# Attention rows with wider steps in the output chain, and the row maxima turned in a bank of their own

## The chip, the cores and the metric

One Trainium2 chip, one core of it. The metric is the device time of one execution in microseconds; the kernel before is given as the median of three runs. A profiled execution of it is read beside that.

## The reference, cut to what matters

The program is one layer on 8 sequences ("rows" from here on) of 512 tokens with 128 features: a Mamba-2 mixer with a residual and a layer norm, then attention with 16 heads of 8, a projection, a layer norm, and a mixture of 8 experts of which each token takes 2, then two more layer norms. The part that this case is about:

```
q, k, v = split(x @ w_qkv);  scores = q @ k.T / sqrt(8), causal
attn = softmax(scores);  o = (attn @ v) @ w_o
h = layernorm(x + o) * g1 + b1
probs = softmax(h @ wg);  the two largest of 8, their weights, top-2 experts
```

For a stable softmax the kernel needs the maximum of each query's scores before it can exponentiate them. It computes the scores twice: once to take the maxima, and once more, turned, with the maximum already subtracted by three extra rows of the operands.

## The kernel before, in words

After the Mamba stage the eight rows go through attention one after the other, on five in-order engines: TensorE (PE), VectorE (DVE), ScalarE (ACT), GpSimd (POOL) and SyncE (SP, which issues most DMAs). The order of each engine's work is a list written out ahead by `schedule(b)`. A row has 44 steps (`NEXP`). In step s, in this order: unit s of the exponentials of row b (PE: scores, ACT: exp); the units of the maxima of row b+1 that are due (44 units over steps 0 to 35, `MAX_DONE_AT`; PE makes the scores, DVE reduces them); the products with v that are due (`PV_LAG` steps after their exponentials); then the placed operations of `PLACES`; then the pieces of the routing chain (`CHAIN_AT`); then the scatters (`SCATTER_AT`; from 44 on they fall in the next row). Row 7 has no maxima to make, and 25 planning pieces on DVE instead.

The placed operations with index 0 and the name "last ..." belong to row b-1, whose output is finished under row b: ACT copies the sums of the last head group (`copy last pv`), PE turns them (`last heads`), DVE divides (`last divide`), PE turns the whole output (`out`), ACT copies it, PE multiplies by w_o (`wo`), DVE adds the residual and takes the statistics (`residual`), POOL makes the reciprocal deviation (`rstd`), DVE normalises, POOL applies gain and bias (`gain`, which ends with `h_ready`), PE turns h, ACT copies, PE makes the logits. The chain (`choose`, 21 pieces, each waiting for the one before) picks the experts and the slots; `ranks` is a small set of matmuls before its piece 14. `copy pv`, `heads`, `divide` with index 0 to 2 are row b's own head groups.

The maxima of row b+1, 128 queries by 64, have to be turned (`max rows`: one PE transpose of `mx`, L2018), split in three bf16 parts (`split max`: four DVE operations, L1687 to L1694) and copied by three DMAs into the operand of row b+1 (`store_max`, L1199). PE waits for those DMAs in unit 0 of the next row (`mrows`).

PSUM has eight banks: 0 to 3 for the scores of the maxima (`S_BANKS` = 4, so PE is at most four units ahead of DVE), 4 and 5 for those of the exponentials (PE at most two units ahead of ACT), 6 for the products with v, 7 (`MISC`) for everything else. `heads`, `out`, `wo`, `turn h`, `logits`, `ranks` and `max rows` all write bank 7 and hand it on to each other by waits.

On SP, row 6's h is copied (`copy_h`, L1205) once `h_ready` counts 7; behind that in the same queue stand the fills of the slots, the loads of the expert weights w1 (L1353) and the loads of the expert tiles. When the rows are over, `after()` lays out 78 expert tiles by "beats", and the output chain of row 7 among the first of them (`TAIL`), with the late scatters of row 6.

## Time and profile before

| | us |
|---|---|
| median of 3 runs (lowest, highest) | 933.89 (933.51, 935.15) |
| the profiled execution's own time | 929.62 |
| its span (first to last instruction) | 927.9 |
| PE busy | 727.5 (78%) |
| DVE busy | 642.9 (69%) |
| ACT busy | 482.8 (52%) |
| POOL busy | 415.9 (45%) |

The eight rows take some 356 us of the span, from 342.0 to the first expert tile near 698. A busy share is an average over stages with different limits; what a moved step is worth has to be read from the row that it is moved in. Times in the rows below are counted from the start of the span.

### The profile page before, as it was taken

The numbers are of one execution on the slowest core, as the hardware profiler recorded it, in microseconds if no ns is written. First come the engines' busy times: TensorE is split into PE (matmuls) and PEld (weight loads), VectorE is DVE, ScalarE is ACT, GpSimd is POOL, SyncE is SP. The second block draws the span as 40 slices with busy tenths as digits, with TensorE's granted clock in tenths as the row PEclk, the third lists the DMA queues.
The fourth block names the chain that finished last, engine by engine and source line by source line (L and its number), as shares of the span: only waits on it lengthen the run. The fifth ranks groups of instructions, "written<-read, shape, count | busy, mean of one in ns | idle before, by whom it ended". The sixth has DMA issues, their size and how long they took to land. (4 is left out here: it accounts for less than half of the span.)

```text
span 927.9 us, 18408 instructions
## 1 busy us (share of the span) xinstructions
PE 727.5 (78%) x5462; PEld 489.3 (53%) x5462; DVE 642.9 (69%) x1580; ACT 482.8 (52%) x999; POOL 415.9 (45%) x526
## 2 busy tenths in 40 slices
PE   5888778887446659998989888989778898999600
PEld 3655555655324334454544444544337897999500
DVE  4788889898535557686969586969533576557753
ACT  3555564655132335656655555666654464566524
POOL 1244233444221122246353535363514668767863
PEclk8899999999777868999999999999989999999955
DMA  2000011000056641225252523220152222325341
GB/s 46 18 29 27 31 40 41 23 29 18 35 167 194 215 156 51 78 75 150 76 157 67 125 72 111 71 76 24 38 165 57 74 60 80 91 62 157 116 116 46
DMA packets 80719, 75.76 MB, mean 82 GB/s; under 512 B 15687, under 2 KB 65203, under 8 KB 80622
## 3 DMA queue, kind: packets, MB, share of 16 engines
q1 hardware_dynamic: 74934, 62.45, 23.6%
q0 software_dynamic: 4608, 8.60, 2.7%
q10 hardware_dynamic: 1080, 3.54, 1.1%
q8 instruction: 46, 0.75, 0.3%
q14 instruction: 51, 0.42, 0.1%
HBM read 44.49 MB, written 25.25 MB: 75 GB/s over the span
## 5 line engine op out<-in xcount | busy, mean ns | idle before, releaser
L1538 ACT ACTIVATE pb<-psB 128x512 f32<-128x512 f32 (+1 forms) x352 | 192.0, 559 | 155.1 <-PE psB L2033 130.8
L1675 DVE TENSOR_REDUCE mx<-psB 128x1 f32<-128x384 f32 (+3 forms) x352 | 209.6, 636 | 76.9 <-PE psB L2013 76.3
L2011 PE MATMUL psB<-kx,qx 72*128 72x384 bf16 (+3 forms) x512 | 134.7, 310 | 14.4 <-DMA kx<-k_parts 9.8
L2033 PE MATMUL psB<-qx,kx 75*128 75x256 bf16 (+3 forms) x512 | 129.4, 308 | 19.9 <-DMA qx<-mparts 15.7
L1495 POOL TENSOR_SCALAR_AFFINE_SELECT pb<-pb 128x512 f32<-128x512 f32 x112 | 71.1, 639 | 132.1 <-ACT pb L1538 131.2
L2013 PE MATMUL psB<-hide,ident 128*128 128x128 bf16 x512 | 102.0, 225 | 0.0
L2052 PE MATMUL psB<-pb,vx 128*32 128x512 f32 (+3 forms) x1024 | 96.9, 452 | 0.5 <-POOL pb L1495 0.5
L2158 PE MATMUL psB<-hT_e,w1t 128*128 128x128 f32 x624 | 85.0, 280 | 14.8 <-issue 7.7
L1464 POOL DMA_INDIRECT results<-y_e,hin x78 | 78.4, 1006 | 39.1 <-ACT y_e L1577 19.3
L2033 PEld LDWEIGHTS psB<-qx,kx 75*128 75x128 bf16 x512 | 45.6, 100 | 89.7 <-ACT pb L1538 54.6
L291 POOL TENSOR_TENSOR ra<-upto,a 128x512 f32<-128x512 f32 x32 | 33.4, 1055 | 120.9 <-DVE a L541 120.9
L2158 PEld LDWEIGHTS psB<-hT_e,w1t 128*128 128x128 f32 x624 | 77.0, 194 | 17.3 <-issue 15.0
L2176 PE MATMUL psB<-w2s,gT 128*128 x624 | 84.2, 279 | 1.4 <-ACT gT L1573 1.4
L1457 POOL DMA_INDIRECT slots<-pay,idx x64 | 63.9, 998 | 44.1 <-issue 42.0
L1856 DVE TENSOR_TENSOR pre<-psB,biases 128x512 f32<-128x512 f32 x78 | 53.7, 688 | 42.4 <-PE psB L2158 38.0
L2176 PEld LDWEIGHTS psB<-w2s,gT 128*128 128x128 f32 x624 | 77.6, 196 | 2.0 <-issue 2.0
L2011 PEld LDWEIGHTS psB<-kx,qx 72*128 72x128 bf16 x512 | 51.6, 101 | 33.8 <-DMA kx<-k_parts 10.7
L2013 PEld LDWEIGHTS psB<-hide,ident 128*128 128x128 bf16 x512 | 52.0, 102 | 23.0 <-issue 7.6
L1573 ACT ACTIVATE gT<-pre 128x512 f32<-128x512 f32 x78 | 48.9, 626 | 20.8 <-DVE pre L1856 18.1
L507 DVE SCALAR_TENSOR_TENSOR acc<-psA,cw,acc 128x509 f32<-128x509 f32 (+2 forms) x72 | 53.6, 745 | 4.4 <-ACT acc L374 2.7
L1568 ACT ACTIVATE hT_e<-psB 128x128 f32<-128x128 f32 x78 | 21.4, 274 | 50.8 <-PE psB L2151 46.0
L206 PEld LDWEIGHTS psA<-xdt,mm 128*128 128x128 f32 x256 | 32.2, 191 | 16.2 <-issue 10.1
(238 smaller groups left out, 1345.2 us busy)
## 6 DMA issues: line engine op xcount, KB each, us to landing
qx<-q_parts SPq DMA_DIRECT2D x84, 96.0 KB
kx<-k_parts SPq DMA_DIRECT2D x72, 96.0 KB
hin<-slots SPq DMA_DIRECT2D x78, 65.0 KB, 1.8
ys<-results SPq DMA_DIRECT2D x16, 256.0 KB, 3.6
q_parts<-qpart SPq DMA_DIRECT2D x8, 384.0 KB, 3.8
k_parts<-kpart SPq DMA_DIRECT2D x8, 384.0 KB, 4.3
kx<-k_parts ACTq DMA_DIRECT2D x24, 96.0 KB
xin<-in_L_attn_X SPq DMA_DIRECT2D x8, 256.0 KB
```

What stands on the lines that cost most here:

```text
L1457: nc.gpsimd.indirect_dma_start(out=slots, out_offset=bass.IndirectOffsetOnAxis(ap=idx[q][:, k, t:t + 1], axis=0), in_=pay[k][q][:, t, :], ...
L1464: nc.gpsimd.indirect_dma_start(out=results, out_offset=bass.IndirectOffsetOnAxis(ap=hin[j % RING][:, D:D + 1].bitcast(U32), axis=0), in_=y ...
L1495: nc.gpsimd.affine_select(out=pb[step % PBUF][:, :, 0:P], in_=pb[step % PBUF][:, :, 0:P], compare_op=ALU.is_ge, fill=0.0, base=0, pattern= ...
L1538: nc.scalar.activation(pb[step % PBUF][:, h0:h0 + heads, 0:width], src, ACT.Exp).then_inc(exp_ready, 2 if u == NEXP - 1 else 1)
L1675: nc.vector.tensor_reduce(mx[:, h0:h0 + heads, qt], ps[:, S_BANK + u % banks, 0:heads * width].rearrange("p (h n) -> p h n", n=width), AX. ...
L1856: nc.vector.tensor_tensor(pre[j % 2][:, :, :], ps[:, UP_BANK + j % 2, :].rearrange("p (c n) -> p c n", c=FC), flat[:, bass.ds(at + D, FC)] ...
L2011: nc.tensor.matmul(out, qx[q][0:QK_ROWS, h0 + j, qt * P:(qt + 1) * P], kx[q][0:QK_ROWS, h0 + j, 0:width], start=True, stop=False)
L2013: ins = nc.tensor.matmul(out[:, qt * P:width], ident16[:, :], hide[:, :], start=False, stop=True)
L2033: ins = nc.tensor.matmul(out, kx[q][0:MAX_ROWS, 4 * g + h0 + j, kt * P:(kt + 1) * P], qx[q][0:MAX_ROWS, 4 * g + h0 + j, kt * P:SEQ], start ...
L2052: ins = nc.tensor.matmul(ps[32 * j:32 * (j + 1), PV_BANK, kt * P:SEQ], vx[q][:, kt, 4 * g + j, :], pb[step % PBUF][:, j, 0:width], start=( ...
L2158: ins = nc.tensor.matmul(ps[:, UP_BANK + j % 2, c * P:(c + 1) * P], w1t[j % 4][:, c * P:(c + 1) * P], hTe[j % 2][:, :], start=True, stop=True)
L2176: ins = nc.tensor.matmul(ps[:, y_bank(j), 0:D], gT[j % 2][:, c, :], w2s[:, bass.ds(at + c * D, D)], start=(c == 0), stop=(c == FC - 1))
```

## The change

The output chain of the row ahead gets more steps between its parts; `max rows` and `split max` go one step earlier, and the transpose of the maxima goes to bank 3, which is one of the four banks of the maxima, after the last maximum is made. With that, `max rows` no longer waits for `divide 1` and for piece 16 of the chain, and `heads 2` no longer waits for `split max` but for that piece. The first maximum in bank 3 of the next row waits until the turned maxima have been read. The chain's first 14 pieces move from steps 23 to 29 to steps 27 to 33, the other seven from 33 to 36 to 36 to 40, and the scatters from 37 to 47 to 41 to 51.

```diff
-PLACES = [("copy last pv", 0, 5), ("last heads", GROUPS - 1, 6), ("last divide", GROUPS - 1, 7), ("out", 0, 8), ("copy out", 0, 9),
-          ("spread v", 0, 10), ("wo", 0, 10), ("residual", 0, 11), ("rstd", 0, 12), ("normalise", 0, 14), ("gain", 0, 15),
-          ("copy pv", 0, 16), ("heads", 0, 17), ("divide", 0, 18), ("turn h", 0, 20), ("copy h", 0, 21), ("logits", 0, 22),
-          ("copy pv", 1, 27), ("heads", 1, 28), ("divide", 1, 29), ("gate", 0, 31), ("ranks", 0, 32),
-          ("max rows", 0, 38), ("copy pv", 2, 38), ("split max", 0, 39), ("heads", 2, 41), ("divide", 2, 42)]
-CHAIN_AT = [23 + i // 2 for i in range(14)] + [33, 33, 34, 34, 35, 35, 36]
-SCATTER_AT = [37, 38, 40, 41, 43, 44, 46, 47]
+PLACES = [("copy last pv", 0, 5), ("last heads", GROUPS - 1, 8), ("last divide", GROUPS - 1, 9), ("out", 0, 11), ("copy out", 0, 12),
+          ("spread v", 0, 10), ("wo", 0, 14), ("residual", 0, 15), ("rstd", 0, 16), ("normalise", 0, 18), ("gain", 0, 19),
+          ("copy pv", 0, 16), ("heads", 0, 18), ("divide", 0, 19), ("turn h", 0, 23), ("copy h", 0, 24), ("logits", 0, 26),
+          ("copy pv", 1, 27), ("heads", 1, 29), ("divide", 1, 30), ("gate", 0, 34), ("ranks", 0, 35),
+          ("max rows", 0, 37), ("copy pv", 2, 38), ("split max", 0, 38), ("heads", 2, 41), ("divide", 2, 42)]
+CHAIN_AT = [27 + i // 2 for i in range(14)] + [36, 36, 37, 37, 39, 39, 40]
+SCATTER_AT = [41, 42, 43, 45, 46, 48, 49, 51]
...
+        ROWS_BANK = S_BANK + 3
...
-                src = ps[0:TILES * AH, MISC, 0:P]
+                src = ps[0:TILES * AH, ROWS_BANK, 0:P]
...
+                if S_BANK + u == ROWS_BANK and it * 2 + p > 0:
+                    pe.wait_ge(mpart_ready, row(4, -2))
...
-                nc.tensor.transpose(ps[0:TILES * AH, MISC, 0:P], mx[:, :, :].rearrange("p h t -> p (h t)"),
+                nc.tensor.transpose(ps[0:TILES * AH, ROWS_BANK, 0:P], mx[:, :, :].rearrange("p h t -> p (h t)"),
...
                     elif what == "max rows" and not last:
-                        pe.wait_ge(otok_ready, row(2 * GROUPS, 2 * 2))
-                        if not first:
-                            pe.wait_ge(chosen, before(CHAIN, MOVED))
                         max_rows(after)
...
-                        elif n == 2 and not last:
-                            pe.wait_ge(mpart_ready, after(4, 2))
-                        elif n == 2:
+                        elif n == 2 and not first:
                             pe.wait_ge(chosen, before(CHAIN, MOVED))
```

## Rows read from the trace of the kernel before

**Rows 1.** Stretches: rows 0, 2, 4, 7; length, then busy time (instructions) by engine
```profile
core 0: us, PE busy (x) PEld busy (x) DVE busy (x) ACT busy (x) POOL busy (x), PEclk, DMA share, GB/s
341.96:383.64 41.68, 39.73 (x310) 19.80 (x310) 28.68 (x54) 25.08 (x47) 9.79 (x16) 0.87 0.17 52
...
428.11:472.63 44.52, 40.70 (x367) 21.37 (x367) 34.60 (x90) 26.64 (x53) 22.64 (x30) 1.00 0.39 115
...
517.42:565.37 47.95, 41.85 (x366) 22.47 (x367) 34.78 (x90) 26.63 (x53) 22.50 (x30) 0.96 0.40 97
...
654.38:697.96 43.58, 34.62 (x295) 16.43 (x296) 16.98 (x65) 24.89 (x52) 15.96 (x18) 0.92 0.34 107
```

**Rows 2.** Waits within row 2: who waited for whom, total, times, longest
```profile
PE psB L2033 <- DMA qx<-mparts: 3.1, 2, 1.6
...
PEld psB L2066 <- DVE otok L1704: 0.8, 1, 0.8
```

**Rows 3.** Timeline of PE in row 2: start, busy, line, operation, count
```profile
436.19 1.06 PE L2052 MATMUL psB<-pb,vx 128*32 128x512 f32 x8
437.19 0.65 PE L2066 MATMUL psB<-ident_c,otok 128*128 128x128 f32 x4
...
443.89 0.34 PE L2033 MATMUL psB<-qx,kx 75*128 75x384 bf16 x1
...
467.58 0.27 PE L2018 MATMUL psB<-ident_c,mx 128*64 128x128 f32 x1 [0.39 <-DVE den_r L1782]
...
472.63 0.39 PE L2033 MATMUL psB<-qx,kx 75*128 75x512 bf16 x1 [1.57 <-DMA qx<-mparts]
```

**Rows 4.** Timeline of DVE in row 2
```profile
441.60 0.68 DVE L1711 TENSOR_TENSOR r_c<-psB,r_c 128x512 f32<-128x512 f32 x1
...
445.45 1.29 DVE L1727 TENSOR_SCALAR r_c<-r_c,mv_c,rstd_c 128x128 f32<-128x128 f32 x4
...
453.88 0.56 DVE L1675 TENSOR_REDUCE mx<-psB 128x1 f32<-128x384 f32 x1 [0.98 <-PE psB L2013]
...
455.26 0.69 DVE L1675 TENSOR_REDUCE mx<-psB 128x1 f32<-128x512 f32 x1 [0.50 <-PE psB L2013]
...
456.19 0.68 DVE L1675 TENSOR_REDUCE mx<-psB 128x1 f32<-128x512 f32 x1
...
458.63 0.68 DVE L1675 TENSOR_REDUCE mx<-psB 128x4 f32<-128x512 f32 x1
...
460.37 0.63 DVE L1751 TENSOR_TENSOR sel<-key,kmax 128x32 f32<-128x32 f32 x1
...
466.05 1.28 DVE L1675 TENSOR_REDUCE mx<-psB 128x1 f32<-128x512 f32 x2
...
467.89 0.28 DVE L1687 TENSOR_SCALAR mparts<-psB 64x128 bf16<-64x128 f32 x1
```

**Rows 5.** Timeline of DVE in row 4
```profile
533.67 0.69 DVE L1711 TENSOR_TENSOR r_c<-psB,r_c 128x512 f32<-128x512 f32 x1 [2.68 <-DMA r_c<-x_rows]
```

**Rows 6.** Timeline of SP in row 7: start and time of the issues
```profile
674.05 0.65 SPq L1205 DMA_DIRECT2D pay<-pay  x1
...
685.66 4.15 SPq L1353 DMA_DIRECT2D w1s<-in_L_ffn_w  x8
```

**Rows 7.** Timeline of PE, end of row 7 and expert stage
```profile
695.42 0.33 PE L2151 MATMUL psB<-ident_c,hin 128*128 128x128 f32 x1 [0.95 <-DMA hin<-slots]
...
727.69 0.57 PE L2158 MATMUL psB<-hT_e,w1t 128*128 128x128 f32 x3 [3.20 <-POOL w1t L1218]
```

**Rows 8.** Stretches around the start of row 0; the number behind POOL's is the granted clock
```profile
336.00:342.00 6.00, 0.43 (x2) 0.20 (x2) 1.07 (x4) 0.00 (x0) 0.36 (x1) 0.50 0.53 186
342.00:353.00 11.00, 11.00 (x50) 5.46 (x50) 6.89 (x11) 4.95 (x9) 1.28 (x2) 0.50 0.10 26
```

**Rows 9.** Timeline of POOL: in row 2, then in the expert stage
```profile
460.32 0.63 POOL L1495 TENSOR_SCALAR_AFFINE_SELECT pb<-pb 128x512 f32<-128x512 f32 x1 [3.46 <-ACT pb L1538]
...
711.21 0.97 POOL L1457 DMA_INDIRECT slots<-pay,idx  x1 [0.30 <-issue]
...
724.12 1.28 POOL L1441 TENSOR_TENSOR r_c<-r_c,g1b 128x512 f32<-128x512 f32 x1
```

## The prediction, made blind

> **What bounds the kernel now.** I first cut the span into rows, by the first exponential unit of each. Rows 1, 2, 3, 5 and 6 are alike (44.4 to 44.8 us; row 2 stands for them), row 0 is shorter, row 4 is 3.4 longer, and row 7 is of another kind [rows 1]. In row 2 PE is busy 40.7 of 44.5 and DVE 34.6: neither is full on average, so the order inside the row decides.
>
> Then the waits of row 2 [rows 2]. They have to be read with care. The turning of the output seems to wait 0.8 us for the divide; but the product with v just before it begins at 436.19 and drives PE for 1.0, and the turning starts at its end, 437.19 [rows 3]. That wait is only the weight path standing behind busy columns, and the same 0.8 before `heads 2` is of this kind. Taking those waits away frees nothing. The wait for the maxima's DMA is real: PE stands still 1.57 before unit 0 of the next row [rows 3].
>
> So the end of a row is a chain: last maximum on DVE, transpose on PE, split on DVE, three DMAs, unit 0 of the next row. The last two maxima end at 467.33, the transpose starts at 467.58, the split at 467.89, the next row at 472.63 [rows 3, 4]: 4.74 from split to row. The transpose does not wait for the chain or the bank that the change frees it from; it waits for the last maximum. And DVE has no idle time from 455.26 on [rows 4]: from there the row's length is DVE's queue. What the change does to that queue decides.
>
> **The steady row, step by step** (times from the row's start, 428.11 in row 2).
>
> Up to the residual. PE reaches step 15 at 15.78 [rows 3]. Taken away ahead of it: PE's waits for two ACT copies, some 0.4 and 0.3 as I read the gaps of its timeline. Added: the copy in step 5 now stands before the exponential that frees the bank of unit 8, and PE, no longer delayed by the copy itself, meets it there (about 0.6, a copy's length); and `last divide` in step 9 stands on DVE behind a maximum whose scores PE has just made, while `out` comes two steps later (about 0.35). I take these as equal: step 15 at 15.6. Bounds: 14.9 if neither new wait shows, 16.0 if both are longer. The residual stands behind step 15's maximum (0.7 until its scores are there, 0.6 for it): it starts at 16.9, against 13.5 (441.60) before. Row 4 is a test of that case already: there the residual started at 16.25 because its DMA was late [rows 5], and the row was 3.4 longer than row 2.
>
> From the residual to the logits. DVE then holds 2.0 for the residual and its statistics (441.60 to the next maximum), four maxima of 0.6, 1.2 for the normalising [rows 4], and two more maxima with divide 0 (0.5) between: the maximum that frees the bank for step 23 is done near 24.3. PE, four units ahead, stops for it; behind it stand in one queue the product with v (0.9), the turning of h (0.45) and, three steps on, the logits (0.9). h itself is ready at about the same moment (normalise ends 22.5; the two POOL operations after it take 2.7 as before). So DVE runs dry in steps 24 to 27 for some 2 us in all, where before it ran dry 0.98 and 0.50 [rows 4] around the logits. The n=4 maximum of step 27 starts at 30.7, against 30.5 before (458.63).
>
> From there on DVE is never idle. Before, that took from 30.5 to the last maximum's end at 39.2: 8.7, with ten pieces of the chain in it. Now there are fourteen: the eight pieces that had been done by then come back, four (14 to 17) go behind the last maximum. Two pieces cost 0.33: from 455.26 to 456.19 one maximum and two pieces take 0.93, and a maximum alone 0.60 (two take 1.28, the second's drain in it) [rows 4]. Eight pieces are about 1.4, the four 0.7. The last maximum ends at 30.7 + 8.7 + 0.7 = 40.1, 0.9 later. Before the split now stand the four pieces, 0.7 with their waits, instead of three (0.56): split at 40.75 against 39.78, row 0.9 longer, 45.4. The step by which `max rows` comes earlier brings nothing, as DVE is behind PE at that place; PE and ACT get through steps 38 to 43 before the DMAs land (they did it in about 3.3 after the transpose).
>
> Bounds for the steady row: -1.2 (rival one) and +1.8 (rival three). Five such rows: +4.2 on 222.8. Row 4: the residual, at 16.9, is no longer ahead of its DMA (16.25 before [rows 5]; perhaps 0.2 remain): 45.6 for 47.95, that is -2.35. Row 0 has no chain and no output before it, so the earlier step counts there: -0.7, between 0 and -1.1.
>
> On `sel<-key,kmax`: it takes 0.63 at 460.37 while POOL's select runs from 460.32 to 460.95, and 0.19 in most of its 16 places [rows 4, 9]. The Trainium skill (GPSIMD Engine Reference, Specifications) says that GpSimd's SBUF interfaces are shared with VectorE, with contention for DVE instructions that have two SBUF inputs. By that rule, the trace agrees, more pieces under steps 27 to 33 can meet more selects; rival three is worked out from the row.
>
> **The end of row 7.** SP copies h of row 6 at 674.05, when the gain is done, and everything behind is one queue: the w1 loads at 685.66, then the tiles; PE gets its first tile at 695.42 after a wait of 0.95 [rows 6, 7]. In row 7 the steps are short, but the residual now comes at step 15 behind eight more plan pieces (five of them 0.6 each): 12.4 for 10.9 after the row's start, and h is ready about 0.95 later (its normalising was late anyway by the plan). The first tile is 0.95 later; bounds 0 and +2. PE, with its copy waits gone and its turning of h three steps on, would reach step 40 some 7 us before the tile. Before row 0 it stood still 5.5 and was then held at half clock (1.2 GHz) from 342 to 353 although busy all the time [rows 8]; the same at the head of the expert stage costs up to 5, and I take 2.0, since the first beats have other waits. Bounds 0 and 5.
>
> **The expert stage.** The late scatters of row 6 move from beats 0, 2, 3 to 1, 2, 4, 5, 7 on POOL. The one in beat 5 stands before the gain at 724.12, on a busy POOL: 0.97 and 0.30 of overhead [rows 9]. Behind the gain stands POOL's copy of w1 for which PE waits 3.20 [rows 7]; so +1.3 in full. Those in beats 4 and 7 fall into slack.
>
> The rest (bank 3, its wait for a split of a row ago, `heads 2`, row 5's scatters in row 7) is at nothing: each waits for what ended microseconds earlier. If POOL's scatters held up its selects, PE's step 8 would pay up to 0.5 a row.
>
> **Sum**, against the profiled execution's own 929.62 (span 927.9, and 1.7 around it): +4.2 - 2.35 - 0.7 + 0.95 + 2.0 + 1.3 = +5.4, 935.0. The median of the runs is 4.3 above the profiled one: 939.3.
>
> **Rivals.**
> 1. DVE does not run dry in steps 24 to 27. It decides by whether PE makes step 24's scores before DVE ends step 23's maximum: if the two new waits ahead of step 15 don't show and h is early, DVE's queue is unbroken from the residual (21.1 us of work to the last maximum's end, 16.7 + 21.1 = 37.8, split 38.6). For it: the removed copy waits are real. Against it: PE's own work to step 27, 26.7 by its starts less its waits, leaves little. Rows of 43.3: -6.3 - 4.65 - 0.7 + 4.25 = -7.4, 926.5.
> 2. The end is covered (no clock loss, no later tile, POOL's slack swallows the scatter): +1.15, 935.0. For it: beats of the expert stage have waits. Against it: the POOL wait is the last one there.
> 3. Contention on DVE: two more pieces a row stretched by 0.44 as in the row at 460.37: six rows, +5.3 on the forecast, 944.6.
> 4. The steady row does not change, as the two shifts cancel: row 4 -3.45, row 0 -0.7, end +4.25: 934.0.
>
> TensorE: Matmul & The Clock Gate of the Trainium skill (Part 1) puts it that the default state is throttled and activity releases it; the trace agrees with 0.50 before and after the start of row 0. By that rule without the bound from the beats the end would cost 5 and the sum be 942.
>
> **Chances.** Forecast 0.40, rival one 0.20, two 0.17, three 0.08, four 0.15. Each case has some 3 us of its own. The range 928 to 945 leaves out most of rival one and the upper part of three; the forecast's own is 935 to 943. A difference under 0.2% (1.9 us) can't be told from none: faster 0.22 (rival one and a little of four), same 0.20 (parts of two and four), slower 0.58.
>
> **What would show it.** In the changed trace: residual at 16.9 into the row and the row's last maximum ending near 40; DVE gaps at the maxima of steps 24 to 27; PE's DMA wait at a row's end still above 1; row 4 as long as the others; SP's copy of h about 20.6 into row 7, half clock past the first tile, and a PE wait near 4.5 for POOL's w1 copy. Rows under 44.3 with an unbroken DVE would prove the forecast wrong in its main term.

## The result, and the profile after

The changed kernel takes 949.9 us (median of ten executions, 943.3 to 963.6); ten of the kernel before, taken beside them on the same chip, have a median of 936.8 (932.5 to 950.1). The ratio is 1.015, 95% interval 1.011 to 1.019: slower, by some 14 us. The prediction was 939.3, in a range of 928 to 945: slower, but by 5.4. The times of each version here spread over 6 to 30 us, and the ratios leave out executions more than 1.5% above a kernel's fastest; the medians given beside them leave out none.

The page of the profiled execution (950.88; span 949.2 against 927.9), its busy times and the granted clock in 40 slices of 23.7 us:

```profile
PE 746.9 (79%) x5462; PEld 497.0 (52%) x5462; DVE 644.3 (68%) x1580; ACT 479.9 (51%) x999; POOL 414.3 (44%) x526
...
PEclk8999999998678769999999999999688899999955
```

The instruction counts are those of before. The clock is not: slices 29 to 32, row 7 and the head of the expert stage, read 6, 8, 8, 8. Now the stretches by row, from the start of row 0 to the first tile on PE (length; busy time and count of PE, PEld, DVE, ACT, POOL; granted clock; DMA share; GB/s). They answer to [rows 1].

```profile
342.95:384.38 41.43, 39.74 (x309) 20.03 (x309) 28.58 (x54) 24.70 (x47) 9.57 (x16) 0.85 0.18 51
384.38:431.04 46.66, 42.50 (x366) 21.85 (x367) 34.99 (x90) 25.97 (x54) 15.32 (x22) 0.96 0.28 77
431.04:476.52 45.48, 40.90 (x366) 21.26 (x367) 34.98 (x90) 26.51 (x54) 22.71 (x30) 1.00 0.39 112
476.52:523.27 46.75, 42.54 (x367) 21.82 (x367) 34.98 (x90) 25.82 (x53) 22.00 (x29) 0.96 0.37 109
523.27:571.18 47.91, 42.73 (x366) 21.80 (x367) 35.09 (x90) 26.16 (x54) 22.39 (x29) 0.96 0.40 97
571.18:617.18 46.00, 42.00 (x367) 21.92 (x367) 34.99 (x90) 26.17 (x54) 22.35 (x29) 0.97 0.31 88
617.18:665.09 47.91, 43.90 (x367) 22.57 (x368) 35.59 (x93) 26.17 (x54) 22.38 (x29) 0.93 0.15 46
665.09:711.21 46.12, 36.90 (x274) 16.31 (x275) 14.45 (x64) 24.52 (x51) 11.99 (x14) 0.76 0.29 91
```

Only row 2 runs at full clock (2.4 GHz) from end to end, and it is 45.48, where the forecast said 45.4. The other steady rows have some microseconds at half clock (1.2 GHz), and are up to 2.4 longer. Row 7, to the first tile, is at 0.76.

How the two profiled executions differ, term by term (row starts are those of unit 0 on PE; each term is a difference of such starts):

| | before | after | difference | forecast |
|---|---|---|---|---|
| start of row 0 | 341.96 | 342.95 | +1.0 | 0 |
| row 0 | 41.68 | 41.43 | -0.25 | -0.7 |
| rows 1, 2, 3, 5, 6 | 222.8 | 232.8 | +10.0 | +4.2 |
| row 4 | 47.95 | 47.91 | 0.0 | -2.35 |
| row 7 to the first tile | 41.0 | 46.1 | +5.1 | +0.95 |
| first tile to the first product with w1 | 2.5 | 4.7 | +2.1 | +2.0, with the next |
| from there to that of the 21st tile | 52.4 | 56.5 | +4.1 | +1.3 |
| from there to the end | 177.6 | 176.8 | -0.8 | 0 |
| sum | | | +21.3 | +5.4 |

This pair is 21.3 apart, the runs 14: two executions of one kernel differ by more than the size of the forecast, and why they do is part of what follows.

The ends of rows 2 and 3 and the head of the expert stage in PE's timeline (start, busy, line, operation, tiles, shapes, count, and in brackets the idle time before it and what ended it); rows 2 and 3 answer to [rows 3], the last two to [rows 7]:

```profile
473.46 1.06 PE L2055 MATMUL psB<-pb,vx 128*32 128x512 f32 x8
474.46 0.65 PE L2063 MATMUL psB<-ident_c,oT 128*128 128x128 f32 x4
...
476.52 0.39 PE L2036 MATMUL psB<-qx,kx 75*128 75x512 bf16 x1 [0.96 <-DMA qx<-mparts]
...
519.14 1.94 PE L2055 MATMUL psB<-pb,vx 128*32 128x512 f32 x8
521.00 1.12 PE L2063 MATMUL psB<-ident_c,oT 128*128 128x128 f32 x4
521.91 0.80 PE L2036 MATMUL psB<-qx,kx 75*128 75x256 bf16 x6
523.27 0.38 PE L2036 MATMUL psB<-qx,kx 75*128 75x512 bf16 x1 [0.56 <-ACT pb L1539]
...
711.21 0.47 PE L2154 MATMUL psB<-ident_c,hin 128*128 128x128 f32 x1 [5.94 <-DMA hin<-slots]
...
748.60 1.62 PE L2161 MATMUL psB<-hT_e,w1t 128*128 128x128 f32 x6 [4.28 <-POOL w1t L1219]
```

Rows 2 and 3 are the same to 0.1 us until step 41. There the product with v takes 1.06 in the one and 1.94 in the other, the turning 0.65 and 1.12: twice the time, half the clock. PE then reaches the row's last units so late that the row no longer ends with the maxima's DMA but with ScalarE's exponential: row 3 is 46.75 long, row 2 45.48. Around that place, the 5 us ahead of the fall and the stretch at half clock:

```profile
513.90:518.90 5.00, 3.48 (x34) 1.30 (x32) 4.69 (x17) 3.26 (x8) 0.63 (x1) 1.00 0.21 73
518.90:522.30 3.40, 3.40 (x16) 1.36 (x15) 0.31 (x2) 0.75 (x2) 1.75 (x2) 0.50 0.14 34
```

DVE in row 2, row 4 and row 7 [rows 4, 5]:

```profile
448.01 0.68 DVE L1712 TENSOR_TENSOR r_c<-psB,r_c 128x512 f32<-128x512 f32 x1
...
457.54 1.29 DVE L1676 TENSOR_REDUCE mx<-psB 128x1 f32<-128x512 f32 x2 [0.50 <-PE psB L2016]
459.15 1.29 DVE L1676 TENSOR_REDUCE mx<-psB 128x1 f32<-128x512 f32 x2 [0.32 <-PE psB L2016]
461.42 0.69 DVE L1676 TENSOR_REDUCE mx<-psB 128x4 f32<-128x512 f32 x1 [0.98 <-PE psB L2016]
...
462.94 0.59 DVE L1746 TENSOR_TENSOR key<-lg,m 128x32 f32<-128x32 f32 x1
...
465.55 0.60 DVE L1754 SCALAR_TENSOR_TENSOR lg<-sel,lg 128x32 f32<-128x32 f32 x1
...
471.83 0.27 DVE L1688 TENSOR_SCALAR mparts<-psB 64x128 bf16<-64x128 f32 x1
...
541.42 0.69 DVE L1712 TENSOR_TENSOR r_c<-psB,r_c 128x512 f32<-128x512 f32 x1 [1.09 <-DMA r_c<-x_rows]
...
676.83 0.26 DVE L1701 RECIPROCAL rc<-psB 128x16 f32<-128x16 f32 x1 [10.90 <-PE psB L2063]
```

Row 2 starts at 431.04. The residual is at 448.01, 16.97 into the row (forecast 16.9). DVE runs dry for 0.50, 0.32 and 0.98 in steps 24 to 27 (1.8; forecast "some 2 us"). The maximum of step 27 starts at 30.38 (30.7), the split at 40.79 (40.75). Two pieces of the chain are stretched from 0.2 to 0.6, where row 2 of before had one, and the `sel` that had been stretched there is not.

SP in row 7 [rows 6], and POOL ahead of its copy of w1 [rows 9]:

```profile
690.71 0.65 SPq L1206 DMA_DIRECT2D pay<-pay  x1
...
702.41 3.82 SPq L1354 DMA_DIRECT2D w1s<-in_L_ffn_w  x8
```

```profile
744.22 0.97 POOL L1458 DMA_INDIRECT slots<-pay,idx  x1 [0.30 <-issue]
745.21 1.28 POOL L1442 TENSOR_TENSOR r_c<-r_c,g1b 128x512 f32<-128x512 f32 x1
```

Row 7 starts at 665.09, so the copy of h is 25.6 into the row (19.7 before; forecast 20.6).

### The profile page after: what moved, and what is told of

Read it like the earlier page. It is cut to its first block and busy times, and to the rows that moved or that the text cites. A ratio compares the mean times of both kernels' runs of the same rounds, so it can differ in the third digit from the quotient of the medians.

```text
span 949.2 us, 18409 instructions
## 1 busy us (share of the span) xinstructions
PE 746.9 (79%) x5462; PEld 497.0 (52%) x5462; DVE 644.3 (68%) x1580; ACT 479.9 (51%) x999; POOL 414.3 (44%) x526
## 5 line engine op out<-in xcount | busy, mean ns | idle before, releaser
L1539 ACT ACTIVATE pb<-psB 128x512 f32<-128x512 f32 (+1 forms) x352 | 188.1, 560 | 161.7 <-PE psB L2036 130.4
L2014 PE MATMUL psB<-kx,qx 72*128 72x384 bf16 (+3 forms) x512 | 135.3, 310 | 20.6 <-DVE mx L1676 10.8
L2036 PE MATMUL psB<-qx,kx 75*128 75x256 bf16 (+3 forms) x512 | 134.9, 320 | 19.7 <-ACT pb L1539 12.5
L2055 PE MATMUL psB<-pb,vx 128*32 128x512 f32 (+3 forms) x1024 | 103.5, 479 | 0.0
L2036 PEld LDWEIGHTS psB<-qx,kx 75*128 75x128 bf16 x512 | 47.7, 104 | 90.9 <-ACT pb L1539 53.7
L1857 DVE TENSOR_TENSOR pre<-psB,biases 128x512 f32<-128x512 f32 x78 | 53.6, 688 | 45.2 <-PE psB L2161 40.9
L2014 PEld LDWEIGHTS psB<-kx,qx 72*128 72x128 bf16 x512 | 51.6, 101 | 41.6 <-DVE mx L1676 20.9
```

Source lines behind the costliest of these rows:

```text
L1539: nc.scalar.activation(pb[step % PBUF][:, h0:h0 + heads, 0:width], src, ACT.Exp).then_inc(exp_ready, 2 if u == NEXP - 1 else 1)
L2014: nc.tensor.matmul(out, qx[q][0:QK_ROWS, h0 + j, qt * P:(qt + 1) * P], kx[q][0:QK_ROWS, h0 + j, 0:width], start=True, stop=False)
L2036: ins = nc.tensor.matmul(out, kx[q][0:MAX_ROWS, 4 * g + h0 + j, kt * P:(kt + 1) * P], qx[q][0:MAX_ROWS, 4 * g + h0 + j, kt * P:SEQ], start ...
L2055: ins = nc.tensor.matmul(ps[32 * j:32 * (j + 1), PV_BANK, kt * P:SEQ], vx[q][:, kt, 4 * g + j, :], pb[step % PBUF][:, j, 0:width], start=( ...
```

## The experiments

I started from two statements. Theory A: the row is longer by its order, as forecast, and what is lost beyond that goes with TensorE at 1.2 GHz around the row ends. Against it: an accident of one execution, bank 3, the scatters, or SP's queue.

### What repeats

The changed kernel, unaltered.

> The changed kernel once more, unaltered, to see what of its profile repeats. Theory A (the row is longer by its order, and TensorE's clock falls at row ends because PE has thin work there): rows that stay at full clock are 45.4 to 45.6 again, most of the row ends show a stretch at 1.2 GHz, though not the same ones, and those rows are 46.0 to 46.8; time 945 to 955, ratio 1.015. Rival B (the half clock at the row ends was an accident of the one profiled execution): this profile shows as few of them as the kernel before does (two to four rows in all), rows of 45.5 throughout, and a total some 5 us lower.

Measured: median 945.3 (939.7 to 951.1), ratio 1.012 (1.003 to 1.022). Rows 1 to 6 of its profile: 45.50, 46.22, 48.03, 45.95, 46.66, 45.57. Rows 1, 4 and 6 have clock 1.00; rows 2, 3 and 5 have 0.96, 0.93 and 0.96. Rows 3 and 4, and the residual of row 4 on DVE:

```profile
477.64:525.67 48.03, 44.02 (x367) 22.56 (x367) 35.09 (x90) 26.19 (x54) 22.43 (x29) 0.93 0.35 106
525.67:571.62 45.95, 40.95 (x366) 21.25 (x367) 35.08 (x90) 26.53 (x54) 22.75 (x30) 1.00 0.39 101
```

```profile
543.02 0.69 DVE L1712 TENSOR_TENSOR r_c<-psB,r_c 128x512 f32<-128x512 f32 x1 [0.30 <-DMA r_c<-x_rows]
```

Theory A holds in the main: two rows at full clock are 45.5 again, and half clock is again at row ends, but at other ones, while the kernel before's profile has clock 1.00 in all of rows 1, 2, 3, 5 and 6. But it is at three of six ends, not at most, and the profiled execution is 7.4 shorter than the first (943.45 against 950.88), much as rival B had it: how often the clock falls is partly chance. The first tile came 40.9 after row 7's start, not 46.1, so the 5.1 of the table goes with the 14.3 us at half clock with which row 7 happened to begin (below), not with the order alone.

### Which half of the change

The two halves apart, and the late chain without the late output.

> Only the second half of the change: the output chain, the routing chain and the scatters at the steps of the kernel before; the maxima turned in bank 3 at step 37, split at 38, with the waits of the change. Theory A: the transpose waits for the last maximum on DVE as before, so the row stays 44.3 to 44.6 and the time is that before, ratio 1.000 within 0.003. Rival C (bank 3's new wait, or the split in front of step 38's other work, costs something): rows 0.3 or more longer, ratio 1.003 or above. If the bank pays after all (the wait for the old bank was real): rows 44.0 and ratio 0.996.

> Only the first half: the wider steps of the output chain, the routing chain and the scatters, with the maxima turned in the output's bank at step 38 and split at 39 as before. Theory A: all of the loss is here: full-clock rows 45.4 to 45.6 (the three late pieces at step 39 stand beside the split, perhaps 0.2 less or more), ratio 1.013 to 1.018. Rival C (bank 3 carries part of the loss): rows 45.0 or less, ratio 1.008 or less.

> The changed kernel with the output steps of the kernel before up to the logits (last heads 6, out 8, wo 10, residual 11, normalise 14, turning of h 20, logits 22), but the routing chain, gate, ranks and scatters at the late steps of the change. It asks whether the loss is from the late residual (DVE dry in steps 24 to 27) or from the fourteen pieces in DVE's full stretch from step 27. Theory A1 (the pieces in the full stretch): PE paces DVE up to step 27, which starts at 30.3 to 30.7 as in both kernels; then fourteen pieces instead of ten, row 45.2 to 45.5, total 942 to 948. Theory A2 (the dry steps): without the dry steps the early relief of eight pieces carries over, the maximum of step 27 starts some 1.2 earlier, row 44.2 to 44.6, total 934 to 939.

The first is the changed kernel with the three tables of the kernel before, but for two entries; the third is the first with two more entries and two tables of the change:

```diff
-          ("max rows", 0, 38), ("copy pv", 2, 38), ("split max", 0, 39), ("heads", 2, 41), ("divide", 2, 42)]
+          ("max rows", 0, 37), ("copy pv", 2, 38), ("split max", 0, 38), ("heads", 2, 41), ("divide", 2, 42)]
```

```diff
-          ("copy pv", 1, 27), ("heads", 1, 28), ("divide", 1, 29), ("gate", 0, 31), ("ranks", 0, 32),
+          ("copy pv", 1, 27), ("heads", 1, 28), ("divide", 1, 29), ("gate", 0, 34), ("ranks", 0, 35),
...
-CHAIN_AT = [23 + i // 2 for i in range(14)] + [33, 33, 34, 34, 35, 35, 36]
-SCATTER_AT = [37, 38, 40, 41, 43, 44, 46, 47]
+CHAIN_AT = [27 + i // 2 for i in range(14)] + [36, 36, 37, 37, 39, 39, 40]
+SCATTER_AT = [41, 42, 43, 45, 46, 48, 49, 51]
```

The second (the steps alone) is the kernel before with the three tables of the change, in which "max rows" stands at 38 and "split max" at 39.

The stretch of row 2, of the bank alone and then of the late chain:

```profile
429.34:473.78 44.44, 40.77 (x367) 21.38 (x367) 34.57 (x90) 26.69 (x54) 22.69 (x30) 1.00 0.40 115
```

```profile
429.01:473.94 44.93, 40.99 (x366) 21.36 (x367) 34.77 (x90) 26.52 (x53) 22.50 (x30) 1.00 0.40 115
```

Rows 1 and 5 of the steps alone:

```profile
382.59:428.41 45.82, 40.91 (x366) 21.27 (x367) 35.32 (x90) 26.18 (x53) 15.80 (x23) 1.00 0.28 79
...
573.88:625.27 51.39, 46.96 (x366) 23.28 (x367) 35.62 (x90) 26.33 (x53) 22.58 (x30) 0.87 0.26 79
```

The bank alone is worth 0.1 us a row (44.44 against 44.52 in row 2); its time, 940.8 median of four beside 937.0, can't be told from before. The late chain alone makes a row of 44.93, a half of the loss; its maximum of step 27 starts at 30.13, 0.24 ahead of the changed kernel's, and one piece is stretched, not two. So neither A1 (45.2 to 45.5) nor A2 (44.2 to 44.6) was right: the pieces in DVE's full stretch cost 0.4 to 0.5, the late output with its dry steps the other half. Its ratio is 1.014 (1.007 to 1.020), much over six times 0.45; in its profile rows 3 and 4 are 46.1 and 52.1 long, at clock 0.96 and 0.84, so here too the rest goes with half clock. The steps alone are worst: 961.3, ratio 1.028 (1.019 to 1.037), where I had expected 1.013 to 1.018. Rows 4 to 6 are at clock 0.87 and 51.3 to 51.5 long. Each of these three rows has, from some 1.5 us after its start, 13.7 us at half clock, and row 5 is 5.6 longer than row 1.

### Holding TensorE busy at the row ends

> The changed kernel with two more matmuls of 512 columns (0.22 us each at full clock; nobody reads them, they go to a bank of scores that is free there) ahead of each of the exponential units 39, 40, 41 and 43 of every row but the last. PE has some 2.4 us of waits in these steps, so they should cost the row nothing by themselves. Theory A (part of the loss is TensorE at 1.2 GHz at the row ends, because PE has little to do in the last steps): no row end at half clock, all steady rows 45.4 to 45.6, rows 0 to 6 some 5 us shorter in all than in the profile of the changed kernel; total 940 to 946. Rival D (the half clock doesn't hang on PE's own work there): half-clock stretches at as many row ends, and rows longer by up to 1.0 from the added matmuls; total 950 or more.

> The kernel before with the eight added matmuls per row (two ahead of each of the units 39, 40, 41, 43) and nothing else: the control for the run with them in the changed kernel. Theory A: the profiled row ends of the kernel before are at full clock but for row 4, so they can save little here: 0 to 4 us, ratio 0.996 to 1.000. Rival F (the added matmuls make any version faster by the same 8 to 10 us, so that the changed kernel's loss has nothing to do with the clock): ratio 0.990 or below.

> The wider steps alone, maxima turned in the old bank at step 38, with the same eight matmuls per row. That version's profile showed 13.7 us of 1.2 GHz at each of three row starts and rows of 51.3 to 51.5, against 45.8 in the one at full clock. Theory A (all beyond 45.8 is the clock, none of it the bank): rows 45.6 to 45.9 in every row but the fourth, total 940 to 946, some 18 lower than without. Rival G (the old bank at the wider steps is late by itself): rows of 47 and more that the added matmuls don't shorten, total over 950.

```diff
+WARM, WARM_AT = 2, (39, 40, 41, 43)
...
+def warm(p):
+    for _ in range(WARM):
+        nc.tensor.matmul(ps[:, S_BANK, 0:SEQ], kx[p % 2][0:MAX_ROWS, AH - 1, 0:P],
+                         qx[p % 2][0:MAX_ROWS, AH - 1, :], start=True, stop=True)
...
 if what == "exp":
+    if n in WARM_AT and not last:
+        warm(p)
     exp_unit(row, it, p, n)
```

Rows 1, 2, 3, 5 and 6 of the changed kernel with the added matmuls:

```profile
381.77:427.25 45.48, 42.31 (x375) 22.06 (x375) 34.99 (x90) 26.55 (x54) 15.84 (x23) 1.00 0.28 78
427.25:472.75 45.50, 42.31 (x374) 22.05 (x374) 34.98 (x90) 26.32 (x54) 22.45 (x30) 1.00 0.40 113
472.75:518.37 45.62, 42.36 (x375) 22.07 (x375) 34.98 (x90) 26.31 (x54) 22.41 (x30) 1.00 0.37 112
...
565.83:611.39 45.56, 42.35 (x375) 22.04 (x375) 34.98 (x90) 26.26 (x54) 22.39 (x30) 1.00 0.31 89
611.39:656.98 45.59, 42.36 (x375) 22.05 (x375) 35.66 (x94) 26.32 (x54) 22.43 (x30) 1.00 0.16 46
```

The 5 us up to 472.70, just before the end of row 2:

```profile
467.70:472.70 5.00, 4.51 (x32) 2.03 (x29) 2.35 (x11) 3.34 (x7) 2.08 (x3) 1.00 0.12 35
```

PE is busy for 4.51 of them, every one of these rows is at full clock and they are within 0.14 of each other; work was added and the kernel became faster. Median 941.4 (937.3 to 947.1), ratio to the kernel before 1.003 (0.999 to 1.006), against 1.012 and 1.015 without: about 9 to 11 us by the middles of these ratios, for 1.76 us of matmuls a row. Rival D falls. The size is loose, as the versions with and without the matmuls were timed in different sittings, and two profiles put 4 to 5 us of it in these five rows (227.8 in all, against 232.8 and 232.0).

The mean granted clock over the whole span, recorded for every execution, agrees: 0.904 in the changed kernel's first set of executions and 0.912 in the second, 0.918 with the matmuls, 0.912 in 76 of the kernel before. Among those 76 a low clock goes with a long time (0.924 with 930.4, 0.890 with 960.0). In the second sitting both kernels had 0.912, and there the changed one's mean was 5.6 us above the other's, 945.3 against 939.7: about what the order alone costs.

The control says that the matmuls do not help every version: the kernel before with the same matmuls is not faster, ratio 1.012 (1.001 to 1.023), where I had expected 0.996 to 1.000. Rival F falls too. Why it was slower is only half clear from its profile: row 4 took 50.7 behind its bias loads; row 7 took 45.1 with 17.1 us at half clock in it, after a wait of 2.9 of PE for a divide that stands behind the plan on DVE; and in two rows SP issued the maxima's DMAs slowly (see the last section).

With the steps alone the matmuls took the median from 961.3 to 946.5, 15 of the 18 expected, and five of the rows 1 to 6 to 46.1 to 46.4 at clock 1.00; the sixth, row 2, still had 13.7 us at half clock and took 51.2. But 46.2 is not the 45.6 to 45.9 expected, and rival G has a part in it: with the old bank these rows are 0.6 longer than the 45.5 to 45.6 with bank 3, though the split is at 40.9 in both. The three issues for the maxima take longer on SP there; its timeline, of the steps alone with the matmuls in row 3, and then of the changed kernel with them:

```profile
525.02 2.42 SPq L1200 DMA_DIRECT2D qx<-mparts  x3
```

```profile
514.85 1.81 SPq L1201 DMA_DIRECT2D qx<-mparts  x3
```

What lengthens those issues is not settled. So the bank, worth 0.1 us a row at the old steps, goes with 0.6 at the new.

### The first tile and SP's queue

> The changed kernel with SP's queue in row 7 in another order: the eight loads of w1 (3.8 us of issue) and the eight fills (8.0) ahead of the copy of h of row 6, not behind it. Theory A (the first tile is late because h is late and 12 us of SP's issues stand behind its copy): from h ready to the first tile on PE 20.5 us become about 10; row 7 to the first tile 46.1 becomes about 41 or less, where PE's own work ends; the total is 5 to 8 lower than the changed kernel's. Rival E (the tiles wait for the scatters or for the plan on DVE, not for SP's issues): the first tile no more than 1 earlier.

```diff
-copy_h(sp, end, 0)
-sp.dma_start(r[:, :, :], x1_rows[BATCH - 1]).then_inc(x1r_loaded, 16)
 sp.wait_ge(e_ps, (BATCH - 1) * NEXP)
-for e in range(E):
-    fill(0, e)
 sp.wait_ge(s_ps, (BATCH - 1) * NMAX)
 for e in range(E):
     sp.dma_start(w1s[:, e * F:(e + 1) * F], w1[e]).then_inc(w1_loaded, 16)
+for e in range(E):
+    fill(0, e)
+copy_h(sp, end, 0)
+sp.dma_start(r[:, :, :], x1_rows[BATCH - 1]).then_inc(x1r_loaded, 16)
```

SP's timeline with it:

```profile
690.76 0.70 SPq L1206 DMA_DIRECT2D pay<-pay  x1
...
694.82 12.85 SPq L1319 DMA_DIRECT2D hin<-slots  x12
```

The first tile's load is issued 4.1 after the copy of h, not 16.6 (690.71 to 707.28), and row 7 to the first tile is 36.4, against 46.1 and, in the execution without the half clock, 40.9. PE no longer waits for the tile there. The median is 941.5, ratio 1.004 (1.000 to 1.009), 4 to 8 below the unaltered kernel's: theory A's 5 to 8, roughly. Yet rows 4 to 6 of this profile were 47.9 each, at clock 0.93: the two losses are separate.

### All together, and on the old steps

> Both of the last two, and the eight small bias loads of row 3 spread over rows 2 to 5 (row 4's residual waits for a DMA behind them). Theory A: what is left against the same three edits on the unchanged steps is the order of the row alone: five or six rows at +0.9 to 1.1, so 5 to 7 us. Total 932 to 938. If the clock or SP's queue were not the cause of the rest, 945 or more.

> The same three edits with the output, routing and scatter steps of the kernel before, and the maxima turned in bank 3 at step 37. Theory A: rows of 44.3 to 44.5 with row 4 among them (3 less), no half clock at the row ends, the first tile 1 to 3 earlier: 925 to 930, ratio about 0.99 to the kernel before. Against it: the first tile is bounded by PE's own work in row 7, and then the early loads bring nothing here: 931 to 934.

The third edit, in SP's queue:

```diff
 if b == 3:
     sp.dma_start(biases[:, :, 0:D], over_partitions(bb2)).then_inc(biases_loaded, 16)
-    for e in range(E):
+    sp.dma_start(g2b[:, :], over_partitions(g2)).then_inc(biases_loaded, 16)
+if 2 <= b < 6:
+    for e in range(2 * (b - 2), 2 * (b - 1)):
         sp.dma_start(biases[:, e, D:BIAS], bb1[e].rearrange("(c p) -> p c", p=P),
                      allow_slow_non_contiguous=True).then_inc(biases_loaded, 16)
-    sp.dma_start(g2b[:, :], over_partitions(g2)).then_inc(biases_loaded, 16)
```

The changed kernel with the three edits, rows 4 and 7:

```profile
525.10:570.64 45.54, 42.35 (x374) 22.04 (x375) 34.97 (x90) 26.27 (x54) 22.37 (x30) 1.00 0.37 102
...
661.76:694.99 33.23, 29.45 (x274) 13.81 (x274) 14.39 (x63) 23.13 (x49) 12.26 (x14) 1.00 0.49 142
```

931.5, ratio 0.991 (0.987 to 0.995). Row 4 is 45.5 like the others: that is the 2.4 which the forecast had counted, and which the DMA behind the bias loads in SP's queue, together with half clock, had withheld in the first profile. Row 7 takes 33.2 at full clock throughout. The same three edits on the old steps gave 937.7, ratio 0.998 (0.993 to 1.003): 6 us more, where I had expected 5 to 7 less. Its split is at 39.7 in rows 1, 2, 4 and 6, as it should, but row 1 ends 0.9 and row 4 1.4 later than its split explains, and row 7 takes 45.2, because turning h at step 20 waits 2.9 for the divide behind the plan, and 17.1 us of half clock begin there. That is where the wider steps are better: in row 7.

### A version that beats both

> A version meant to beat both: rows 0 to 6 with the output and routing steps of the kernel before, scatters at the late steps of the change, the maxima turned in bank 3; row 7 with the steps of the change; the added matmuls at row ends, and 20 more (4.4 us) where PE waits for row 0's maxima; w1 and fills ahead of the copy of h, small bias loads spread. It also asks why the version with the early scatters had row ends 0.9 to 1.5 longer than its split explains. Theory H (the scatters beside the maxima's three DMAs make them late): rows 44.3 to 44.5 throughout, total 922 to 928. Rival (DMA timing by chance, or the bias loads): some rows again 45.2 to 45.9, total 928 to 934.

> The same with the routing chain and its scatters at the late steps too in rows 0 to 6 (output steps as before up to the logits). Its rows at full clock were 44.94, so theory A gives 44.9 to 45.0 in every row and a total about 3 over the last version's if that one has 44.4; lower than it if early pieces or scatters disturb the row end.

> The faster version with row 6's scatters in row 7 at steps 41, 42, 43, 43, 44, 45, 46, 48, so that none stands in beat 5 ahead of the gain on POOL. By the term of the forecast (+1.3 for that scatter) PE's wait for POOL's copy of w1 falls from 4.3 to 3.2 and the total by about 1: 923.5 to 924.5 median. If beats before that wait hide it: no difference. Against the kernel before: ratio 0.985 to 0.995.

> The faster version once more, beside the last: 924 to 927, PE's wait for POOL's copy of w1 4.3, steady rows 44.3 to 44.4.

PLACES_ROWS holds the places of the bank alone; the last change is best4's alone:

```diff
+CHAIN_ROWS = [23 + i // 2 for i in range(14)] + [33, 33, 34, 34, 35, 35, 36]
+SCATTER_ROWS = [41, 42, 43, 45, 46, 48, 49, 51]
...
+def places(b):
+    return PLACES if b == BATCH - 1 else PLACES_ROWS
...
-SCATTER_AT = [41, 42, 43, 45, 46, 48, 49, 51]
+SCATTER_AT = [41, 42, 43, 43, 44, 45, 46, 48]
```

Two rows (5 and 7) of best4, and its wait for POOL's copy of w1:

```profile
570.00:614.36 44.36, 42.16 (x375) 22.16 (x375) 34.56 (x90) 26.73 (x54) 22.49 (x30) 1.00 0.34 92
...
658.88:692.14 33.26, 29.49 (x273) 13.77 (x274) 14.43 (x64) 23.22 (x49) 12.31 (x14) 1.00 0.50 142
```

```profile
726.59 1.76 PE L2190 MATMUL psB<-hT_e,w1t 128*128 128x128 f32 x8 [3.20 <-POOL w1t L1241]
```

| version | median (executions) | before beside it | ratio, 95% interval |
|---|---|---|---|
| best2 | 925.0 (5) | 938.6 | 0.997 (0.992 to 1.002) |
| best2 once more | 927.5 (4) | 941.9 | 0.988 (0.981 to 0.995) |
| best3, late chain | 930.3 (10) | 938.6 | 0.997 (0.993 to 1.001) |
| best4 | 925.3 (6) | 941.9 | 0.984 (0.979 to 0.989) |

best4 beats both kernels. Its six executions are also steadier: 923.5 to 929.9, where 23 of the kernel before went from 929.5 to 954.0 beside it. best2's own times are no different from best4's; the ratios differ with the executions of the kernel before that they count. In the profiles of best2, best2 once more and best4 the 18 rows 1 to 6 are 44.3 to 45.2, all at clock 1.00, and each row ends 1.6 to 1.9 after the last of the maxima's issues. With scatters at the early steps and the same matmuls (the old steps with all three edits, the kernel before with the matmuls, and the delayed one below with them) 9 of 18 rows end over 2.2 after it or have issues of 2.39 us or more. That fits theory H, that the scatters beside the three DMAs make them late, but doesn't show it. Without the matmuls early scatters did no such harm in the steady rows of the kernel before and of the bank alone. And the steps alone with the matmuls have only late scatters, 1.7 and 4.0 us after the first issue as in the changed kernel with them, and still had issues of 2.4 us or more in six of seven rows. So early scatters are not the only condition; what the condition is stays open. best3 has rows of 44.9 to 45.3 and its median is 3 to 5 over best2's, as expected, though the two ratios of that sitting don't tell them apart.

The 20 matmuls ahead of row 0 brought nothing, and cost something. Row 0 still takes 42.3 to 42.7, and in best2 they ran mostly at half clock, behind the transpose of the maxima. They keep PE busy for 7.91 us from 338.35 to 346.26, and row 0 starts at 346.06, 4.5 after the last of its maxima's issues; in the changed kernel it started 2.4 after, in the one with the matmuls only at the row ends 1.8. I take them for a delay of 2 to 3 us, an estimate from these rows.

Moving the scatter out of beat 5 took PE's wait from 4.3 to 3.2, so that term was nearly right (1.1 for 1.3); in the total, 925.3 against 925.0 and 927.5, it can't be seen.

### The cause by itself

> The kernel before, nothing of the change in it, with six more small VectorE operations in steps 27 to 29 of rows 1 to 6 (each some 0.18 to 0.2 us, result unused, each waiting for the one before it as a piece of the chain does): the row is made some 0.9 to 1.1 longer on DVE at the place where the change made it longer. Theory A (a row that DVE ends later leaves PE waiting at its end, and TensorE then falls to 1.2 GHz at some of the row ends): rows at full clock 45.3 to 45.6; stretches at 1.2 GHz at two or more of the steady row ends; total 940 to 950, that is 2 to 10 more than the six times 1.0. Rival J (the half clock comes from the wider steps themselves, not from the late end): rows 45.3 to 45.6 at full clock throughout but for row 4, total 5 to 6 over the kernel before's.

> The same with the eight added matmuls at the row ends. Theory A: steady row ends at full clock, rows 45.3 to 45.6, total below the last by 2 to 8. The first tile in row 7 may still be late by its own stretch at 1.2 GHz, as in the kernel before with those matmuls. Rival J: no difference between the two.

```diff
+AGAIN = [8, 9, 10, 11, 12, 13]
...
+def idle_piece(row, k):
+    dve.wait_ge(idled, row(len(AGAIN), k))
+    nc.vector.tensor_tensor(spare[:, :, :], lg2[:, :, :], lg2[:, :, :], ALU.is_equal).then_inc(idled, 1)
...
 choose(it, p - 1, n)
+if n in AGAIN and it * 2 + p < BATCH - 1:
+    idle_piece(before, AGAIN.index(n))
```

The six operations cost only 0.3 us a row (44.74 to 44.85 at full clock), as each begins under the tail of the piece ahead of it; I had expected 0.9 to 1.1. The rest is larger: median 949.5, ratio 1.010 (1.005 to 1.015), 10 us for 1.8 us of longer rows. The profiled execution was the longest of the ten (956.5), so its rows show what can happen, not what a middle execution loses. Three rows (2, 4, 5) took 51.6, 49.6 and 50.5, row 4 behind its bias loads. The end of row 1 and the start of row 2:

```profile
426.50:431.50 5.00, 2.95 (x24) 1.29 (x24) 1.78 (x7) 3.01 (x7) 3.18 (x4) 1.00 0.27 85
...
432.10:449.20 17.10, 17.10 (x92) 8.00 (x90) 7.39 (x14) 6.14 (x12) 7.64 (x10) 0.50 0.51 144
```

And the last 5 us of row 2 in the kernel before, after which the clock did not fall:

```profile
467.60:472.60 5.00, 3.00 (x23) 1.33 (x23) 1.80 (x8) 3.06 (x7) 3.21 (x4) 1.00 0.26 85
```

In both PE is busy for 3 of the last 5 us; in one the clock falls 0.6 after the row's start and stays down for 17.1 although PE is busy throughout, in the other it does not. With the added matmuls, in the same sitting, the median is 942.2, 7 us less, the ratio 1.005 (1.001 to 1.009), and the mean clock of the ten executions 0.918 against 0.905, with no half clock at steady row ends (rows 1, 3, 5 and 6 are 44.8 to 45.5; row 2 took 47.0 with issues of 2.62 us, row 4 took 52.0 behind its bias loads). Rival J falls: none of the wider steps are needed to bring the half clock. That the late end of DVE's queue brings it is not shown, as PE's last 5 us are as full as before.

## Why the prediction was off

The direction was right, and so was the mechanism of the row at full clock, to 0.1. It missed in size (a ratio of 1.015 is +14, against +5.4), and the step that failed is named in its own words: "PE and ACT get through steps 38 to 43 before the DMAs land". That holds at full clock only: in the first profile rows 1, 3, 4, 5 and 6 end with a wait for ScalarE's exponential instead, and are up to 2.4 us longer. The sum priced all rows at full clock, and the clock at one place, the head of the expert stage.

- **Five steady rows, +4.2.** Five rows of 45.48 would be 4.6 more than before, where the forecast had 4.2. The profile has +10.0; the other 5.4 go with half clock at the ends of rows 1, 3, 5 and 6. The added matmuls, which change nothing in the order, take this away, and by the ratios are worth 9 to 11 in the whole time.
- **Row 4, -2.35.** Not got in the profiled pair: 47.9. There the step "no longer ahead of its DMA; perhaps 0.2 remain" failed. DVE waited 1.09 at 541.42, 18.15 into the row, for a DMA that had been there at 16.25 before [rows 5]. SP issues the bias loads and then this one only when unit 43 is done, and that comes later against the next row's start now that less of the row's end is spent waiting: the issue is 12.5 into row 4, against 11.6, and the landing took 1 us more. Half clock did the rest. In the second execution the step held: DVE waited 0.30, and the row took 45.95 at full clock. And the 47.95 of the kernel before is the shortest of five such rows with its output steps and its bias loads: the bank alone, the kernel before with the matmuls and the two delayed ones took 51.1, 50.7, 49.6 and 52.0. So this term is not wrong in general, and may be larger than forecast; with a single profile of the kernel before its size stays open. With the bias loads spread the row is 45.5.
- **Row 0, -0.7.** -0.25, and +0.5 in the second execution; row 0 takes 41.0 to 43.3 over all the profiles, so this term can't be told from chance.
- **First tile, +0.95.** +5.1 in the profiled pair, with row 7's first 14.3 us at half clock: DVE waits 10.90 for PE's turning at 676.83, and h is 5.9 later than before. In the second execution, without this, row 7 was 40.9 and not longer than before. The bound of +2 for this term was too tight, as it left out the clock.
- **Head of the expert stage, +2.0 and +1.3.** First tile to first product +2.1; then +4.1 with half clock in it (clock 0.57 over the 6.8 us from 746.6). The scatter ahead of the gain costs 1.1 (4.28 against 3.20; forecast 1.3).
- **Rivals.** DVE ran dry as forecast, so rival one did not occur. Nor did rival two: the clock was lost at the end and the wait for POOL's copy grew. The stretched pieces of rival three are there, one more a row, and are inside the 45.48. The time lay above its 944.6, for another reason. Rival four's unchanged row did not occur.

The rule cited from the Trainium skill (TensorE: Matmul & The Clock Gate, Part 1) had a sentence and a sum (942) of its own, but was applied at one place. The same section says that the gate watches on a period of its own, not started by the kernel. By that rule the same row end can be harmless in one execution and costly in the next. The traces agree (3.00 and 2.95 of 5 us busy; no fall in the one, a row 6.8 us longer in the other), though no run here tests it by itself.

A row end is then to be priced by how thin PE's work is there, not by whether the profile at hand shows a fall.

What decided between 5.4 and 14 is shown so far: the half clock goes with PE's thin work at the row ends (matmuls added there remove it), the time falls with it, by 9 to 11 us across sittings and by 7 in the delayed kernel in one sitting, and a version slower by only 0.3 us a row, with none of the change in it, loses 10 us in the same way. Not shown is why the kernel before escapes it as often as it does, though its row ends are as thin. It does not always escape: some of its own executions are at 945 to 960, with a mean clock of 0.890 to 0.916.

## What to carry to other kernels

Look for places where TensorE's work is thin in every round of a loop, even if the profile at hand shows full clock there: such a place cost 1 to 7 us each time the clock fell at it, and a few unused matmuls into a free bank are the cheap test and can be the cure. They have to be measured, as the kernel before did not gain from the same eight, and twenty ahead of row 0 only delayed it. Price a reordering at both clocks, as the engine that ends a stage at full clock may not be the one that ends it at half. And where executions of one kernel spread by more than the change is worth, compare rows of equal granted clock, not totals.

## What I had not expected of the hardware

- Half clock can last after its cause: 17.1 us with PE busy all of it (the delayed kernel, from 432.1), 13.7 near three row starts of the steps alone, and 3.4 in other rows. And it fell after stretches in which PE worked: 3.48 of 5.00 us ahead of 518.9 in the changed kernel.
- Issuing the maxima's three DMAs takes 1.81 us on SP nearly always, but 2.4 to 2.7 in six of the seven rows of the steps alone with the matmuls, and in two rows each of the kernel before and of the delayed one with them.
- More work made a kernel faster: 8 matmuls a row, 9 to 11 us by the ratios in the changed kernel, 7 in the delayed one.
